# AdaLN block chain: two-bank transposes in the head, lora B of blocks 0 to 5 in three rounded passes, new instruction orders

**Profile.** One profiled execution on the slowest core, in us unless ns is written; L12 is line 12 of the kernel. 1 busy time (PEld: TensorE's weight loads), 2 busy tenths in 40 slices (PEclk: granted clock), 3 DMA queues, 4 the chain that ended last, 5 costly groups with the idle time before them and its releaser, 6 DMA issues.

```text
span 133.2 us, 2825 instructions
## 1 busy us (share of the span) xinstructions
PE 124.4 (93%) x964; PEld 119.2 (89%) x964; DVE 100.5 (75%) x233; ACT 73.1 (55%) x137; POOL 80.6 (61%) x95
## 2 busy tenths in 40 slices
PE   6888999999999999999999999999999999999830
PEld 6777999999899999999999999999999999899710
DVE  3166869999996999489498849884997767975573
ACT  1934496938248736376266807781667363813540
POOL 7879458892365494726585846586466855663070
PEclk9999999999999999999999999999999999999995
DMA  3608717201501101103004020000200020002004
GB/s 80 189 14 198 253 42 182 71 6 54 133 3 38 51 6 53 39 4 82 8 5 159 0 79 5 0 0 18 69 0 0 0 79 5 0 0 79 0 0 158
DMA packets 9265, 7.19 MB, mean 54 GB/s; under 512 B 3555, under 2 KB 8483, under 8 KB 9252
## 3 DMA queue, kind: packets, MB, share of 16 engines
q1 hardware_dynamic: 8688, 6.89, 17.8%
q10 hardware_dynamic: 436, 0.07, 0.3%
q0 software_dynamic: 128, 0.07, 0.2%
HBM read 4.93 MB, written 2.10 MB: 53 GB/s over the span
## 4 chain that ended last, share of the span: by engine, by line
PE 82%; DVE 7%; DMA 4%; POOL 3%; issue 1%; ACT 1%; DVEq 0%; POOLq 0%
PE ps_g L286 6%; PE ps_g L347 6%; PE ps_g L287 6%; PE ps_z L287 5%; PE ps_z L347 5%; PE ps_z L286 5%; PE ps_o L286 5%; PE ps_o L287 5%; PE ps_o L385 5%; PE ps_h L325 5%; PE ps_y L454 4%; PE ps_h L332 2%; DMA wcond<-in_wcond,widx 2%; PE ps_y L290 2%; PE ps_a L415 2%; PE ps_y L291 2%
## 5 line engine op out<-in xcount | busy, mean ns | idle before, releaser
L1289 POOL TENSOR_TENSOR o_lo<-o,o_hi 128x512 fp32r<-128x512 f32 x15 | 19.3, 1287 | 22.4 <-ACT o_hi L1066 22.4
L1285 POOL TENSOR_TENSOR gsilu<-gclip,gsig 128x512 f32<-128x512 f32 x16 | 20.7, 1293 | 8.9 <-ACT gsig L1056 8.8
L679 DVE TENSOR_SCALAR gclip<-ps_g 128x512 f32<-128x512 f32 x16 | 11.0, 688 | 10.7 <-PE ps_g L347 10.7
L286 PE MATMUL ps_g<-xnt_hi,win_hi 128*128 128x256 f32 x66 | 17.9, 294 | 0.0
L287 PE MATMUL ps_g<-xnt_hi,win_lo 128*128 128x256 f32 x66 | 17.1, 282 | 0.0
L286 PE MATMUL ps_z<-xnt_hi,win_hi 128*128 128x256 f32 x62 | 17.1, 297 | 0.0
L1056 ACT ACTIVATE gsig<-gclip 128x512 f32<-128x512 f32 x16 | 10.1, 632 | 12.0 <-DVE gclip L679 12.0
L287 PE MATMUL ps_z<-xnt_hi,win_lo 128*128 128x256 f32 x62 | 16.1, 282 | 0.0
L1066 ACT CAST o_hi<-o 128x512 fp32r<-128x512 f32 x15 | 9.3, 619 | 11.8 <-DVE o L703 11.8
L286 PE MATMUL ps_o<-wout_hi,o_hi 128*128 128x256 f32 x60 | 15.7, 292 | 0.0
L1307 POOL TENSOR_TENSOR f<-f,fbias 128x512 f16<-128x512 f32 x7 | 9.0, 1292 | 10.6 <-DVE f L774 10.6
(11 more groups left out here) (189 smaller groups left out, 355.1 us busy)
## 6 DMA issues: line engine op xcount, KB each, us to landing
xrow<-in_x SPq DMA_DIRECT2D x8, 256.0 KB, 2.8
out<-xrow SPq DMA_DIRECT2D x7, 256.0 KB, 2.2
win<-in_win SPq DMA_DIRECT2D x4, 256.0 KB, 4.3
wdiag<-in_wcond SPq DMA_DIRECT2D x48, 4.0 KB, 1.5
wout<-in_wout SPq DMA_DIRECT2D x1, 512.0 KB, 6.8
wc<-in_wc SPq DMA_DIRECT2D x1, 256.0 KB, 3.9
out<-xrow SPq DMA_DIRECT2D x2, 128.0 KB, 2.0
la<-in_la SPq DMA_DIRECT2D x1, 128.0 KB, 2.8
```

Of the source, the lines that this page charges most:

```text
L286: mm(dst, stat[0], mov[0], start=start, stop=False, **kw)
L679: nc.vector.tensor_scalar(gclip[:, p], bank_g[p][:, :, :], 15.0, -15.0, ALU.min, ALU.max).then_inc(gclip_done[p], 1)
L1285: nc.gpsimd.tensor_tensor(gsilu[:, p], gclip[:, p], gsig[:, p], ALU.mult).then_inc(gsilu_done[p], 1)
L1289: nc.gpsimd.tensor_tensor(o_lo[:, p], o[:, p], o_hi[:, p].bitcast(F32), ALU.subtract).then_inc(olo_done[p], 1)
```

**Timings so far.**

| | before |
|---|---|
| measured, median of 3 | 134.91 us (134.62 to 135.73) |
| the profiled execution's own time | 134.99 us |
| its span | 133.2 us |
| busy: TensorE / VectorE / ScalarE / GpSimd | 124.4 / 100.5 / 73.1 / 80.6 us |
| TensorE busy in 40 to 60 us | 20.00 of 20.00 us |
| VectorE busy in 26 to 40 us | 13.37 of 14.00 us |
| TensorE busy in 124 to 133.3 us | 3.25 of 9.30 us |
| mean granted TensorE clock | 0.989 of full speed |

**Computes.**

```python
h = einsum('bct,bcd->bdt', x, cond_weights[conditions])           # per-sequence mix
xn = (h - mean(h)) * rsqrt(var(h) + 1e-5) * gamma + beta
z, gate = split(xn @ W_in.T)                                      # 256 -> 2 x 512
o = z * sigmoid(clip(z)) * softmax(-dt) * silu(clip(gate))
x1 = x + (o @ W_out.T + h)                                        # 512 -> 256
y = x1 @ W.T + ((x1 @ A[idx].T) @ Bm[idx].T) * scalings[idx]      # lora of rank 16, 8 adapters
scale = max(absmax(y), 1e-7) / 127
q = int8(clip(round(y / scale), -128, 127))                       # per row
out = x1 + float16((q @ weight.T) * scale * w_scale + bias)
```

**Patch.** In the head the transposes of block 0 are made twice, into two PSUM banks: ScalarE makes the high part, with gamma and beta applied, straight from one, while VectorE applies gamma and beta in the other and subtracts the high part there. The addition of epsilon to the variance goes from GpSimd to ScalarE, the diagonal weights of block 1 ahead of the first low part of w_in on GpSimd, and warm-up products are placed otherwise. On the SyncE queue the eight conditioning transfers of block 2 all stand behind the later loads; before, two of them stood ahead. Lora B of blocks 0 to 5 takes three passes of fp32r high and low parts, for which ScalarE and VectorE make the parts of `xam` and `lb`; blocks 6 and 7 keep the plain fp32 product. The rounding of the last tile goes from ScalarE to VectorE, in a tile of its own. All engines get a new order of calls; of these lists only the two ends are shown.

```diff
--- before.py
+++ after.py
-            sp.wait_ge(zeroed, 1)
-            sp.wait_ge(state_done, 1)
-            conditioning(2, 0, 2)
             sp.wait_ge(gathered, 1)
             sp.dma_start(xrow[:, 1], x_dram[1]).then_inc(in_x[1], 16)
+            sp.wait_ge(gathered, 2)
             sp.dma_start(win[:, 1, 0], t_in["win"][:, 1, 0]).then_inc(in_win[1][0], 16)
             sp.dma_start(win[:, 1, 1], t_in["win"][:, 1, 1]).then_inc(in_win[1][1], 16)
             sp.dma_start(wout[:, :, :], t_in["wout"]).then_inc(in_wout, 16)
             sp.dma_start(xrow[:, 2], x_dram[2]).then_inc(in_x[2], 16)
-            conditioning(2, 2)
+            sp.wait_ge(zeroed, 1)
+            sp.wait_ge(state_done, 1)
+            conditioning(2)
...
-                for k in range(KD):
-                    last = nc.tensor.transpose((bank_o, bank_z[1])[t][:, 0, k * P:(k + 1) * P],
-                                               xn[:, t, k * P:(k + 1) * P], ident[:, :])
-                last.then_inc(xnt0_ps, 1)
+                for part, ready in (((bank_o, bank_z[1])[t], xnt0_ps), ((bank_z[0], bank_g[1])[t], xnt0_copy)):
+                    for k in range(KD):
+                        last = nc.tensor.transpose(part[:, 0, k * P:(k + 1) * P], xn[:, t, k * P:(k + 1) * P],
+                                                   ident[:, :])
+                    last.then_inc(ready, 1)
...
             def x1_transpose(b, n=0):
                 u = parts(b)[n]
-                if b == LAST and n == 0:
+                if n == 0 and b > 0:
                     pe.wait_ge(xam_done, b)
...
             def lora_b(b, n=0):
                 u = parts(b)[n]
...
                 if b == 0:
-                    pe.wait_ge(in_lb, 16)
-                pe.wait_ge(xam_done, b + 1 + n)
+                    pe.wait_ge(lblo_done, 1)
+                pe.wait_ge(xam_done if b >= EXACT else xamlo_done, b + 1 + n)
                 for t in range(u.start, u.stop):
-                    last = mm(y_bank(b, u)[:, t, :], xam[:, t * P:(t + 1) * P], lb[:, :], start=False, stop=True,
-                              skip_group_check=True)
+                    rows = slice(t * P, (t + 1) * P)
+                    if b >= EXACT:
+                        last = mm(y_bank(b, u)[:, t, :], xam[:, rows], lb[:, :], start=False, stop=True,
+                                  skip_group_check=True)
+                    else:
+                        last = split_mm(y_bank(b, u)[:, t, :], (xam_hi[:, rows], xam_lo[:, rows]),
+                                        (lb_hi[:, :], lb_lo[:, :]), False, True, skip_group_check=True)
                 last.then_inc(y_ps, 1)
 
...
                     pe.wait_ge(in_ident16, 16)
-                pe.wait_ge(qf_done, b + 1 + n)
+                if n == TILES - 1:
+                    pe.wait_ge(qf_second, 1)
+                else:
+                    pe.wait_ge(qf_done, b + 1)
                 for k in range(KD):
                     for t in range(u.start, u.stop):
                         last = nc.tensor.transpose(y_bank(b, u)[:, k, :].bitcast(F16)[:, t * P:(t + 1) * P],
-                                                   qf[:, t, k * P:(k + 1) * P], ident16[:, :])
+                                                   (qf_last if n == TILES - 1 else qf[:, t])[:, k * P:(k + 1) * P],
+                                                   ident16[:, :])
                 last.then_inc(qt_ps, 1)
 
...
-                keep_warm(11)
+                keep_warm(13)
 
             warm_up()
             mix_first(0)
             mix_first(1)
+            decay_transpose()
             keep_warm(4)
             xn_transpose_first(0)
-            keep_warm(2)
             xn_transpose_first(1)
-            decay_transpose()
             mix(1)
-            keep_warm(4)
             w_in_gate(0, 0)
             w_in_z(0, 0)
             xn_transpose(1)
             w_in_gate(0, 1)
             w_in_z(0, 1)
+            mix(2)
             w_in_gate(1, 0)
-            mix(2)
+            w_in_gate(1, 1)
             w_in_z(1, 0)
+            xn_transpose(2)
             w_out(0, 0)
             w_in_z(1, 1)
+            w_in_gate(2, 0)
+            mix(3)
             w_out(0, 1)
-            w_in_gate(1, 1)
+            w_in_gate(2, 1)
+            w_in_z(2, 0)
             x1_transpose(0)
-            xn_transpose(2)
+            xn_transpose(3)
             w_out(1, 0)
+            w_in_z(2, 1)
+            w_in_gate(3, 0)
+            mix(4)
+            w_out(1, 1)
...
+            x1_transpose(5)
+            w_out(6, 0)
             w_out(6, 1)
+            ffn(4)
+            lora_a(5)
             w_in_z(7, 1)
+            project(5)
             x1_transpose(6)
+            w_out(7, 0)
+            lora_b(5)
+            lora_a(6)
+            project(6)
+            lora_b(6)
             q_transpose(5)
-            w_out(7, 0)
-            lora_a(6)
+            w_out(7, 1)
             ffn(5)
-            w_out(7, 1)
-            project(6)
             x1_transpose(7, 0)
-            lora_b(6)
             x1_transpose(7, 1)
+            q_transpose(6)
             lora_a(7, 0)
             project(7, 0)
             lora_a(7, 1)
+            ffn(6)
             lora_b(7, 0)
-            q_transpose(6)
             project(7, 1)
             lora_b(7, 1)
-            ffn(6)
             q_transpose(7, 0)
+            ffn(7, 0)
             q_transpose(7, 1)
-            ffn(7, 0)
             ffn(7, 1)
...
-            def affine_second():
-                dve.wait_ge(in_gb, 16)
-                dve.wait_ge(xnt0_ps, 2)
+            def affine_first(t):
+                if t == 0:
+                    dve.wait_ge(in_gb, 16)
+                dve.wait_ge(xnt0_copy, t + 1)
                 for k in range(KD):
-                    part = bank_z[1][:, 0, k * P:(k + 1) * P]
+                    part = (bank_z[0], bank_g[1])[t][:, 0, k * P:(k + 1) * P]
                     last = nc.vector.tensor_scalar(part, part, gb[:, k:k + 1], gb[:, KD + k:KD + k + 1],
                                                    ALU.mult, ALU.add)
-                last.then_inc(xnt0_second, 1)
+                last.then_inc(xng0_done, 1)
 
             def xn_low_first(t):
+                dve.wait_ge(xng0_done, t + 1)
                 dve.wait_ge(xnhi0_done, t + 1)
                 rows = slice(t * P, (t + 1) * P)
                 nc.vector.tensor_tensor(
-                    xnt_lo[:, 0, :, rows], (bank_o, bank_z[1])[t][:, 0, :].rearrange("p (k n) -> p k n", k=KD),
+                    xnt_lo[:, 0, :, rows], (bank_z[0], bank_g[1])[t][:, 0, :].rearrange("p (k n) -> p k n", k=KD),
                     xnt_hi[:, 0, :, rows].bitcast(F32), ALU.subtract).then_inc(xnlo0_done, 1)
...
+                if n == TILES - 1:
+                    dve.wait_ge(yinv_done, b + 1 + n)
+                    nc.vector.tensor_scalar(qf_last[:, :], y_bank(b, u)[:, n, :], yinv[:, cut], ROUND,
+                                            ALU.mult, ALU.add).then_inc(qf_second, 1)
...
+            def lb_low():
+                dve.wait_ge(lbhi_done, 1)
+                nc.vector.tensor_tensor(lb_lo[:, :], lb[:, :], lb_hi[:, :].bitcast(F32),
+                                        ALU.subtract).then_inc(lblo_done, 1)
+
+            def xam_low(b):
+                dve.wait_ge(xamhi_done, b + 1)
+                nc.vector.tensor_tensor(xam_lo[:, :], xam[:, :], xam_hi[:, :].bitcast(F32),
+                                        ALU.subtract).then_inc(xamlo_done, 1)
...
             decay_minimum()
+            decay_weights()
+            diagonal_first(0)
             dma_states()
-            diagonal_first(0)
-            decay_weights()
             diagonal_first(1)
             head_stats_first(0)
             head_stats_first(1)
+            decay_columns()
             normalise_first(0)
             normalise_first(1)
-            affine_second()
+            affine_first(0)
             xn_low_first(0)
+            affine_first(1)
             xn_low_first(1)
-            decay_columns()
             head_stats(1)
-            x_plus_h_first(0)
             x_plus_h(1)
             gate_clip(0, 0)
+            z_clip(0, 0)
             win_low(1, 0)
+            z_silu(0, 0)
             win_low(1, 1)
-            z_clip(0, 0)
+            xn_low(1)
             gate_clip(0, 1)
...
             combine(7, 0)
+            z_clip_half(0)
             residual(6)
-            z_clip_half(0)
             z_clip_half(1)
             z_silu_half(0)
             combine_half(0)
+            xam_low(5)
             x1_low(6)
             z_silu_half(1)
             combine_half(1)
+            row_scale(5)
             lora_mask(6)
-            rescale(5)
+            row_scale(6)
             residual(7, 0)
             residual(7, 1)
             x1_low(7, 0)
-            row_scale(6)
             x1_low(7, 1)
+            rescale(5)
             lora_mask(7, 0)
             lora_mask(7, 1)
```

(441 more changed lines are left out.)

50 lines of the change are left out of this document (4 added, 46 removed).

**Effect.** Run time went up by 1.4%.

The changed kernel takes 136.91 us (median, 136.44 to 137.33) against 134.94 us (four runs of the kernel before; 134.91 us was the median of three): 1.014 times as long, 95% interval 1.009 to 1.019. The forecast was 133.0 us, faster.

The account below looks back on a forecast made before the run. The prediction took the time as head, TensorE's own nearly unbroken work, and tail. Gains of 0.3 + 0.9 + 1.1 = 2.3 us, less about 0.5 us of new waits, gave 133.0 us, between 131.4 and 134.9.

Parts of the forecast that it names:

- Block 2's mix and the 0.5 us for new waits: Block 2's mix, asked for near 20 us, gets its weights later; new waits from the orders cost about 0.5 us.
- The strongest way to be not faster: TensorE starves in VectorE's busy 26 to 40 us and at block 2's mix, some 2.5 us of waits: 135.1 us.
- The head, 0.3 us kept: Kernel start: first w_in near 12.5 us instead of 14.35 us, but little of this lasts; 0.3 us gained.
- Lora B, 0.9 us: Six blocks: fp32r passes instead of plain fp32 products save 0.15 us each, 0.9 us together; splitting mostly hides.
- The tail, 1.1 us: Kernel end: first tile finished while the last tile is still being rounded and transposed; 1.1 us gained.

**Why the prediction was wrong.**

The main cause of the loss: the new order of TensorE runs the mixes of blocks 2 to 5 ahead of what the SyncE queue can bring, and TensorE waits. That queue issues the small weight transfers of these blocks one by one, about 1.1 us apart (eight in 8.31 us, of which each issue itself takes 0.32 us), with the x rows and other loads between. With only two transfers to a block instead of eight (the other six weights left out), so that none of these mixes waits, the changed kernel took 133.36 us instead of 136.91 us, while the same cut left the kernel before unchanged (134.93 us). With all transfers kept and eight other loads moved off the queue the changed kernel took 134.93 us. With only the order of loads on the queue put back as before, it took 136.57 us, and block 3's transfers began no earlier (23.05 against 22.99 us), so that order is not the main cause.

- **Block 2's mix and the 0.5 us for new waits: the step that failed.** The prediction compared the queue with TensorE's new order for block 2 alone, where it was right that the weights come late, and allowed 0.5 us for all new waits, which it looked for on VectorE. The trace shows 0.20 us at block 2's mix, but 1.59 us at block 3's, 0.18 at block 4's and 0.33 at block 5's, and 3.3 us of span came back with two transfers to a block. What was missed could be read in the kernel before: there the last weights of blocks 3, 4 and 5 landed at 31.9, 43.1 and 52.6 us, and their mixes started at 35.95, 50.13 and 65.61 us, so the queue had about 4, 7 and 13 us to spare. With two transfers to a block, so with nothing to hold them, the new order starts these mixes at 30.28, 40.56 and 49.35 us. That is 1.6, 2.5 and 3.2 us before the weights landed even in the kernel before, and the last of these is about the loss. The later waits are short only because each wait has already delayed the mixes behind it.
- **The strongest way to be not faster** was put at 135.1 us, with 2.5 us of waits at VectorE's busy stretch and at block 2's mix. The kind of loss was right, the place was not: between 26 and 40 us VectorE was busy only 10.76 of 14 us. With two transfers to a block it was busy 12.66 us there, and TensorE all 14 us.
- **The head, 0.3 us kept.** The first w_in came at 12.01 us, against the forecast 12.5 us. Block 1's transpose then waited 0.89 us for its normalised rows, a loss of the kind that was forecast. Once block 1's first gate group and block 2's mix were done, nothing was left (22.99 against 22.89 us before); with two transfers to a block it was 22.57 us, so 0.32 us were kept there. That is one trace of each kernel: in the kernel before, whose mixes do not wait for the queue, the same point came at 23.06 us instead of 22.89 us in the trace with two transfers to a block, so about 0.2 us is scatter.
- **Lora B, 0.9 us.** Taken from the starts in TensorE's timeline, the products of blocks 0 to 5 cost 5.17 us as plain fp32 and 4.32 us in three passes: 0.85 us. Where nothing hid it, with two transfers to a block, putting the plain product back cost about 0.75 us of span and 0.57 us of time (133.93 against 133.36 us). The term was nearly right; with all eight transfers it could not be resolved (137.06 against 136.91 us).
- **The tail, 1.1 us.** It gave 0.58 us (8.16 us from the last lora B's start to the end before, 7.58 us after). The first tile's finish was meant to run while the last tile is rounded. But VectorE first did the 0.87 us rescale of block 6, and only then the row maxima of the first tile, whose rounding so started at 127.57 us; the rescale and finish of both tiles then stood one behind the other, from 129.47 to 132.27 us. No run changed this order, so how much of the missing 0.5 us it made is not shown.

Without the queue's limit the total would have come out near: 133.0 us was forecast (the sum, 1.8 us off 134.9 us, gives 133.1), and the changed kernel with two transfers to a block took 133.36 us. Part of that is luck: the tail gave 0.5 us less than forecast, and the 0.5 us set aside for new waits was then not needed.

The Trainium skill, "DMA: Bandwidth & Descriptors", section "Anatomy of one DMA", puts the fixed cost of a DMA on GpSimd's path at about 2.0 us, mostly completion. Block 3's small transfers on the SyncE queue landed 1.4 to 2.3 us after issue, which is near it, though on another path. It was the spacing of the issues, 1.14 us, that made the loss, more than the time to landing.

**What to carry to other kernels.**

When an order moves a consumer earlier, check for each block, not only the first, that its producer is that early too; a transfer queue has a timetable of its own, which can be read from the start and length of its groups. Here blocks 3, 4 and 5 had about 4, 7 and 13 us of slack, and the new order wanted them 5.7, 9.6 and 16.3 us earlier. A queue with slack before can become the bound after, and then an earlier start elsewhere is worth nothing: in one run the first w_in came 1.4 us later, and block 3's mix stayed where it was. A wait that the profile puts down to "issue" on an instruction that reads loaded data is worth a look at the queue that loads it.

**What the runs showed that was not expected.**

The recorded idle time of the matmuls (2.3 us at the mixes) understated the loss (3.3 us of span); the idle time of the weight loads (3.0 us) was nearer.

Most runs of the kernels that split lora B took longer outside the recorded span. Time less span was 1.9 to 2.5 us for the changed kernel and for it with two transfers to a block, and 1.9 to 2.4 us with the queue's order put back. It was 1.7 to 1.9 us with the plain product in all blocks, the kernel before among them. With the eight loads moved off the queue lora B is split too, and it was 1.8 to 2.3 us, so the split alone does not tell the two groups apart. Between the two kernels with two transfers to a block the difference is some 0.2 us (0.75 us of span against 0.57 us of time). What causes it stays open.
